# Expert tiles of 256 rows instead of 128, with stationary weights in both products

**Profiler page.** The page is one execution under the profiler, slowest core; times in us unless marked ns, Lnnn a source line. Parts: engine busy times, 40 slices in busy tenths (PEclk is TensorE's granted clock), DMA queues, the critical chain, the costliest instruction groups (busy, mean ns, idle before and its releaser), DMA issues.

```text
span 645.5 us, 8609 instructions
## 1 busy us (share of the span) xinstructions
PE 549.4 (85%) x2466; PEld 333.4 (52%) x2466; DVE 422.6 (65%) x819; ACT 253.7 (39%) x526; POOL 152.9 (24%) x144
## 2 busy tenths in 40 slices
PE   6899989999999999994999997334689575999992
PEld 2343344454444444451544443223689565999992
DVE  1124767977887887789779789975664332555550
ACT  0144434445444443442444444501534222455550
POOL 0000000000000000002888100000137777645452
PEclk9999989999999999996999999656879979999997
DMA  9959999999999999998699997830012222322210
GB/s 342 394 197 277 340 309 266 350 326 269 347 322 282 336 337 274 294 346 233 205 274 323 337 258 170 283 82 0 18 40 74 66 71 76 93 64 75 65 58 12
DMA packets 36733, 136.97 MB, mean 212 GB/s; under 512 B 6631, under 2 KB 17691, under 8 KB 34385
## 3 DMA queue, kind: packets, MB, share of 16 engines
q1 hardware_dynamic: 29552, 120.53, 60.8%
q0 software_dynamic: 4480, 8.87, 4.3%
q10 hardware_dynamic: 2656, 7.03, 3.0%
HBM read 121.72 MB, written 15.34 MB: 212 GB/s over the span
## 4 chain that ended last, share of the span: by engine, by line
PE 49%; DMA 22%; DVE 9%; POOL 7%; issue 5%; DVEq 3%; SPq 1%; ACT 1%; ACTq 1%; POOLq 0%
PE ps L333 23%; DMA ring<-x_main 14%; PE ps L475 7%; PE ps L485 6%; DMA bc_scratch<-bcs 5%; POOL expert_scratch L956 5%; PE ps L409 3%; POOL tokens_out L971 3%; DVEq L653 3%; DMA par<-late 2%; PE ps L377 2%; PE ps L398 1%; PE ps L341 1%; PE ps L372 1%; PE ps L417 1%
## 5 line engine op out<-in xcount | busy, mean ns | idle before, releaser
L333 PE MATMUL ps<-ring,wt 128*128 128x512 f32 x576 | 272.1, 609 | 12.0 <-DMA wt<-w_main 6.0
L333 PEld LDWEIGHTS ps<-ring,wt 128*128 128x128 f32 x576 | 105.3, 192 | 135.9 <-issue 115.3
L956 POOL DMA_INDIRECT expert_scratch<-hrow,slot x65 | 79.1, 1217 | 320.5 <-DVE slot L886 301.0
L971 POOL DMA_INDIRECT tokens_out<-ring x75 | 73.6, 981 | 162.7 <-DVE ring L931 148.8
L475 PE MATMUL ps<-xe,w1e 128*128 128x128 f32 x600 | 83.4, 284 | 0.0
L485 PE MATMUL ps<-ring,hid 128*128 x600 | 83.0, 283 | 0.0
L475 PEld LDWEIGHTS ps<-xe,w1e 128*128 128x128 f32 x600 | 77.0, 201 | 0.0
L485 PEld LDWEIGHTS ps<-ring,hid 128*128 128x128 f32 x600 | 75.7, 198 | 0.7 <-issue 0.2
L756 DVE TENSOR_TENSOR_SCAN dB<-dA,dB 128x2080 f32<-128x2080 f32 x16 | 71.9, 4492 | 1.5
L575 ACT ACTIVATE dA<-delta,acol 128x256 f32<-128x256 f32 x128 | 52.8, 494 | 30.2 <-DVE delta L768 30.2
L641 ACT ACTIVATE hid<-ps 128x512 f32<-128x512 f32 x75 | 44.8, 598 | 41.8 <-PE ps L475 41.7
(11 more groups left out here) (147 smaller groups left out, 463.1 us busy)
## 6 DMA issues: line engine op xcount, KB each, us to landing
ring<-x_main SPq DMA_DIRECT2D x96, 768.0 KB, 12.8
bcr<-bc_scratch SPq DMA_DIRECT2D x32, 1040.0 KB, 11.1
ring<-expert_scratch SPq DMA_DIRECT2D x75, 69.0 KB, 1.9
expert_scratch<-w1e ACTq DMA_DIRECT2D x10, 512.0 KB, 4.9
ring<-w SPq DMA_DIRECT2D x2, 1536.0 KB, 13.2
ring_rem<-x_rem SPq DMA_DIRECT2D x16, 96.0 KB, 15.9
tokens_out<-ring POOLq DMA_INDIRECT x75, 2.3
wt<-w_main ACTq DMA_DIRECT2D x6, 192.0 KB, 9.4
```

Source lines behind the costliest of these rows:

```text
L333: m = pe.matmul(psT[c % 2][:, :], wt[:, t, :], ring[:, t // SK, (t % SK) * CW:(t % SK + 1) * CW], start=(t == 0), stop=False)
L956: nc.gpsimd.indirect_dma_start(out=xsd, out_offset=bass.IndirectOffsetOnAxis(ap=slot[:, t:t + 1], axis=0), in_=hrow[:, t, :], in_offset=No ...
L971: nc.gpsimd.indirect_dma_start(out=out.rearrange("b l d -> (b l) d"), out_offset=bass.IndirectOffsetOnAxis(ap=x[:, O_TK:O_TK + 1].bitcast( ...
```

**Starting point.**

| What | Value |
|---|---|
| time, median of 3 runs | 650.6 us (646.48 to 650.9) |
| the profiled execution | 647.33 us, its span 645.5 us |
| busy: TensorE / VectorE / ScalarE / GpSimd | 549.4 / 422.6 / 253.7 / 152.9 us |
| TensorE busy, 500 to 510 us, granted clock | 6.35 of 10 us, 1.00 |
| TensorE busy, 580 to 600 us, granted clock | 20.00 of 20 us, 1.00 |
| GpSimd busy, 520 to 540 us | 15.40 of 20 us |
| VectorE busy, 580 to 600 us | 11.43 of 20 us |

**Task.**

```python
raw = jnp.einsum('bnd,de->bne', x, w_gating)          # x: layer-normed tokens
probs = jax.nn.softmax(raw, axis=-1)
idx1 = jnp.argmax(probs, axis=-1)                     # one expert of 6 for each token
...
xn = _layernorm(expert_in, gamma)
hidden = jax.nn.gelu(jnp.einsum('ebcd,edh->ebch', xn, w1), approximate=False)   # 128 -> 512
expert_out = jnp.einsum('ebch,ehd->ebcd', hidden, w2)                           # 512 -> 128
out = jnp.einsum('ebcd,bnec->bnd', expert_out, combine)
h = h + out
```

**Modification.** A tile has 256 rows, 21 and 22 of them in the two batches. Both products keep weights stationary and move 256 columns of tokens; the down product's result is therefore transposed, is copied out by ScalarE, and is transposed back on TensorE before the gate. VectorE copies both weight blocks of a tile. Ten loaded tiles and six gated ones have places; the work tiles of the expert stage lie in the buffer that the scan used. The second batch's routing and scatters stand in earlier steps, four scatters a step instead of two. The scan's product with C is made in place in `dB`.

```diff
+XR = 256
+NXB = [((t1 - t0) * 128 + E * (XR - 1)) // XR for t0, t1 in BATCH]
...
+NY = 6
...
+        xs_sb = flat_ring[:, o:o + 2 * NU * RW].rearrange("p (a t b) -> p a t b", a=NU, t=2)
+        flat_bc = bcr[:, :, :].rearrange("p a b -> p (a b)")
+        w1e = flat_bc[:, 0:2 * H].rearrange("p (q f) -> p q f", q=2)
+        w2e = flat_bc[:, 2 * H:4 * H].rearrange("p (q f) -> p q f", q=2)
...
+        psXi, psUp, psDn, psYo = ps[0:2], (ps_up[:, 0, :], ps_up[:, 1, :]), ps[7], ps[6]
...
+        RANKS_STEP = 3
...
             for a in range(NXT):
...
-                    sp.wait_ge(s_add[a % NU], 16 * (a // NU))
-                sp.dma_start(xs_sb[:, a % NU, :], xsd[a * 128:a * 128 + 128, :]).then_inc(s_xs[a % NU], 16)
+                    sp.wait_ge(s_add[a % NU], 32 * (a // NU))
+                sp.dma_start(xs_sb[:, a % NU, :, :], xs_v[a]).then_inc(s_xs[a % NU], 16)
...
 # TensorE, expert_step(s)
-                    pe.transpose(ps[a % 2][:, 0:128], xnr[:, a % 2, :], ident).then_inc(s_xp, 1)
+                    for t in range(2):
+                        m = pe.transpose(psXi[a % 2][:, t * 128:t * 128 + 128], xnr[:, a % 2, t, :], ident)
+                    m.then_inc(s_xp, 1)
                 a = s - 1
...
-                        m = pe.matmul(ps[2 + a % 2][:, c * 128:c * 128 + 128], w1e[:, a % 2, c * 128:c * 128 + 128],
+                        m = pe.matmul(psUp[a % 2][:, c * XR:c * XR + XR], w1e[:, a % 2, c * 128:c * 128 + 128],
                                       xe[:, a % 2, :], start=True, stop=True)
                     m.then_inc(s_up, 1)
                 a = s - 2
                 if 0 <= a < NXT:
-                    e = pe.value_load(texp[0:1, a:a + 1], min_val=0, max_val=(E - 1) * H)
                     pe.wait_ge(s_hid, a + 1)
-                    if a >= 2:
-                        pe.wait_ge(s_dn_out, a - 1)
+                    if a >= 1:
+                        pe.wait_ge(s_dn_out, a)
                     for c in range(4):
-                        m = pe.matmul(ps[4 + a % 2][:, 0:D], hid[:, a % 2, c * 128:c * 128 + 128],
-                                      w2_sb[:, ds(e + c * D, D)], start=(c == 0), stop=(c == 3))
+                        m = pe.matmul(psDn[:, 0:XR], w2e[:, a % 2, c * 128:c * 128 + 128], hid[:, a % 2, c, :],
+                                      start=(c == 0), stop=(c == 3))
                     m.then_inc(s_dn, 1)
+                a = s - 3
+                if 0 <= a < NXT:
+                    pe.wait_ge(s_dn_out, a + 1)
+                    if a >= 1:
+                        pe.wait_ge(s_ys, a)
+                    if a == RANKS_STEP - 2:
+                        pe.wait_ge(s_rank_out, 2)
+                    for t in range(2):
+                        m = pe.transpose(psYo[:, t * 128:t * 128 + 128], yt[:, a % 2, t * 128:t * 128 + 128], ident)
+                    m.then_inc(s_yp, 1)
...
 # ScalarE, expert_step(s)
+                a = s - 2
+                if 0 <= a < NXT:
+                    act.wait_ge(s_dn, a + 1)
+                    if a >= 2:
+                        act.wait_ge(s_yp, a - 1)
+                    nc.scalar.activation(yt[:, a % 2, :], psDn[:, 0:XR], ACT.Copy).then_inc(s_dn_out, 1)
...
 # VectorE
             def outputs(k):
                 dr()
-                nc.vector.tensor_tensor(hC[:, :], dB[:, :], bcr[:, k % 2, NS * FW:2 * NS * FW], ALU.mult).then_inc(s_hc, 1)
+                nc.vector.tensor_tensor(dB[:, :], dB[:, :], bcr[:, k % 2, NS * FW:2 * NS * FW], ALU.mult).then_inc(s_hc, 1)
...
             def weights(a):
                 e = dve.value_load(texp[0:1, a:a + 1], min_val=0, max_val=(E - 1) * H)
                 if a >= 2:
-                    dve.wait_ge(s_up, a - 1)
-                nc.vector.tensor_copy(w1e[:, a % 2, :], w1_sb[:, ds(e, H)]).then_inc(s_w1e, 1)
+                    dve.wait_ge(s_dn, a - 1)
+                nc.vector.tensor_copy(w1e[:, a % 2, :], w1_sb[:, ds(e, H)])
+                nc.vector.tensor_copy(w2e[:, a % 2, :], w2_sb[:, ds(e, H)]).then_inc(s_w1e, 1)
 
             def gated(a):
-                x = xs_sb[:, a % NU, :]
-                dve.wait_ge(s_dn, a + 1)
-                nc.vector.scalar_tensor_tensor(out=ys_sb[:, a % NU, :], in0=ps[4 + a % 2][:, 0:D], scalar=x[:, O_GA:O_GA + 1],
-                                               in1=x[:, 0:D], op0=ALU.mult, op1=ALU.add).then_inc(s_dn_out, 1)
+                dve.wait_ge(s_yp, a + 1)
+                if a >= NY:
+                    dve.wait_ge(s_add[(a - NY) % NU], 32 * ((a - NY) // NU + 1))
+                for t in range(2):
+                    x = xs_sb[:, a % NU, t, :]
+                    i = nc.vector.scalar_tensor_tensor(out=ys_sb[:, a % NY, t, :], in0=psYo[:, t * 128:t * 128 + 128],
+                                                       scalar=x[:, O_GA:O_GA + 1], in1=x[:, 0:D], op0=ALU.mult, op1=ALU.add)
+                i.then_inc(s_ys, 1)
...
-            for s in range(NXT + 3):
+            for s in range(NXT + 4):
+                if s == 2:
+                    route_mask(1)
                 if s == 3:
-                    route_mask(1)
-                if s == 5:
                     route_gate(1)
-                if s == 6:
+                if s == 4:
                     route_slots(1)
                     dr()
                 if s < NXT:
                     norm_rows(s)
                     weights(s)
-                if s >= 3:
-                    gated(s - 3)
+                if s >= 4:
+                    gated(s - 4)
...
 # GpSimd: store(a) issues two indirect stores of 128 rows
-                if a == 5:
+                if a == 2:
                     pool.wait_ge(s_route, 2)
-                if a >= 5:
-                    for t1 in range(t, min(t + 2, NT)):
+                if a >= 2:
+                    for t1 in range(t, min(t + 4, NT)):
                         scatter(1, t1)
```

More of the change, by code:

```diff
@@ L38 @@
 BATCH = [(0, 32), (32, NT)]
-NXB = [((t1 - t0) * 128 + E * 127) // 128 for t0, t1 in BATCH]
+XR = 256
+NXB = [((t1 - t0) * 128 + E * (XR - 1)) // XR for t0, t1 in BATCH]
 BASE = [0, NXB[0]]
@@ L125, in tower @@
         dB = sb("dB", [128, NS * FW])
-        hC = sb("hC", [128, NS * FW])
+        ys_sb = sb("ys", [128, NY, 2, D])
         zcls = sb("zcls", [128, 2, G, HB])
@@ L140, in tower @@
         texp = sb("texp", [1, NXT], I32)
[L141 to L146, removed]
+        fill_sb = sb("fill", [128, 1024], I32)
+        ps = [None if 2 <= i < 6 else ctx.enter_context(nc.psum_tensor(f"ps{i}", [128, 512], F32)) for i in range(8)]
+        ps_up = ctx.enter_context(nc.psum_tensor("ps_up", [128, 2, 1024], F32))
         psT = ps[0:2]
-        psX, psI, psZ, psB, psO, psR = ps[2:8]
-        xsd = nc.dram_tensor("expert_scratch", [NXT * 128, RW], F32).ap()
+        psX, psI, psZ, psB = (ps_up[:, i // 2, 512 * (i % 2):512 * (i % 2) + 512] for i in range(4))
+        psO, psR = ps[6:8]
+        xsd = nc.dram_tensor("expert_scratch", [NXT * XR, RW], F32).ap()
         bcd = nc.dram_tensor("bc_scratch", [2, 32, FW], F32).ap()
@@ L156, in tower @@
         o = 2 * E * H
[L157 to L161, removed]
+        assert o + 2 * NU * RW <= SLOTS * SK * CW
+        xs_sb = flat_ring[:, o:o + 2 * NU * RW].rearrange("p (a t b) -> p a t b", a=NU, t=2)
+        flat_bc = bcr[:, :, :].rearrange("p a b -> p (a b)")
+        w1e = flat_bc[:, 0:2 * H].rearrange("p (q f) -> p q f", q=2)
+        w2e = flat_bc[:, 2 * H:4 * H].rearrange("p (q f) -> p q f", q=2)
+        hid = flat_bc[:, 4 * H:8 * H].rearrange("p (q c f) -> p q c f", q=2, c=4)
+        xe = flat_bc[:, 8 * H:9 * H].rearrange("p (q f) -> p q f", q=2)
+        xnr = flat_bc[:, 9 * H:10 * H].rearrange("p (q t f) -> p q t f", q=2, t=2)
+        yt = flat_bc[:, 10 * H:11 * H].rearrange("p (q f) -> p q f", q=2)
+        psXi, psUp, psDn, psYo = ps[0:2], (ps_up[:, 0, :], ps_up[:, 1, :]), ps[7], ps[6]
+        fill = fill_sb[:, :]
+        NZ = -(-NXT * XR // 128 * RW // 1024)
         ident = cst[:, C_ID:C_ID + 128]
@@ L246, in tower @@
         s_dn_out = sem("s_dn_out")
+        s_yp = sem("s_yp")
+        s_ys = sem("s_ys")
         s_add = [sem(f"s_add{i}") for i in range(NU)]
@@ L310, in _ @@
                     sp.dma_start(w2_sb.rearrange("p (e c d) -> p (e c) d", e=E, c=H // 128), w2).then_inc(s_ew, 16)
+            xs_v = xsd.rearrange("(n t p) d -> n p t d", t=2, p=128)
             for a in range(NXT):
@@ L316, in _ @@
                 if a >= NU:
-                    sp.wait_ge(s_add[a % NU], 16 * (a // NU))
-                sp.dma_start(xs_sb[:, a % NU, :], xsd[a * 128:a * 128 + 128, :]).then_inc(s_xs[a % NU], 16)
+                    sp.wait_ge(s_add[a % NU], 32 * (a // NU))
+                sp.dma_start(xs_sb[:, a % NU, :, :], xs_v[a]).then_inc(s_xs[a % NU], 16)
             for i in range(NU):
-                sp.wait_ge(s_add[i], 16 * len(range(i, NXT, NU)))
+                sp.wait_ge(s_add[i], 32 * len(range(i, NXT, NU)))
         @block.tensor
```

(57 more changed lines are left out.)

**Effect.** Run time went up by 13.4%.

The changed kernel takes 738.5 us (median of 4 runs, 736.14 to 738.96) against 650.75 us before (median of 4): ratio 1.1337, 95% interval 1.1294 to 1.138, that is 88 us more. The profiled execution has a span of 737.2 us, 91.7 us above the span before.

The account below looks back on a forecast made before the run. The prediction took TensorE, held each step by VectorE's late copies, as the bound: stage start 453 us, 41 steps of 6.3 us (258), and 40 for routing, filling and draining, make 751 us (720 to 778); slower 0.90.

Parts of the forecast that it names:

- A new cycle between the engines: Expert stage: VectorE's copies for tile s wait for the down product of s-2 in that step; TensorE stands still 2.4 us.
- Through which wait: Expert stage: TensorE's transposes of s-3, in the single output bank, wait for the gate; the next normalise comes behind it too.
- The size of the step: Expert stage: 3.9 us of TensorE work and 2.4 us standing still; 6.2 us, taken as 6.3 for a sagging clock.
- VectorE's stretch: Two copies, two gates, two normalises while TensorE stands still: about 0.9 + 0.65 + 0.6, with 0.3 for hand-overs, 2.4 us.
- the sag of the clock: Expert stage: the step becomes a little more than 6.2 us where TensorE's clock sags; at 69% busy it was granted 0.90.
- The part outside the steps: Expert stage, outside the 41 steps: routing of the second batch (12 to 15 us), filling and draining add 40 us in all.
- TensorE's own work per tile: Expert stage, 256-row tile: sixteen passes 3.5 us, four transposes some 0.4 more, 3.9 us a tile.
- 0.22 us for a pass of 256 columns: Expert stage, TensorE: a 256-column pass takes about 0.22 us, set beside 0.47 us for 512 columns; sixteen are 3.5 us.
- TensorE's work grows a little with the larger tiles: Expert stage: 43 tiles of 3.9 us are 168 us against 142 before; only the fixed costs per tile shrink.
- GpSimd, with two stores and four scatters a step, stays within the six places for gated tiles: Expert stage: GpSimd's two stores and four scatters a step stay within the six gated buffers; no time given.
- a kernel whose copies do not hold TensorE: Alternative case, expert stage: 41 steps of 3.9 us plus 36 end at 649 us, no slower than before; within 1% had 0.06.
- The scan sums in place change nothing: Scan: making the sums in place changes nothing; no size given.

**Why the prediction was right.**

The forecast was 751 us (720 to 778), slower; 738.5 us was measured. The main cause of the 88 us is that VectorE's weight copies had two places in SBUF, the on-chip memory, and so had to wait for the down product that TensorE issues in the same step, with the gate and the next normalise queued behind them: TensorE waited for that chain in each step. With a third place for the weights, and nothing else changed, the kernel took 671.5 us, 67 us less.

Point by point:

- *A new cycle between the engines holds TensorE in each step.* Right. VectorE starts its copy 0.15 us after the down product ends (603.92 against 603.77), after 4.09 us of idling, and TensorE's transposes wait 1.57 us for the gate. The Trainium skill's page "Perfetto Trace Analysis" (section "Optimization Strategy") says that the same gap, repeated on the engine that should be saturated, can mean that there is not enough SBUF or PSUM (the memory of TensorE's output banks) for the next tile, by buffer count or tile sizes. The trace agrees: the 1.57 us recurred in the steady steps and went with one more buffer.
- *Through which wait.* The prediction named two, the single output bank and the normalise behind the copies. Both are there, and they run out together: behind the gate TensorE still has 0.41 us of transposes, which end at 605.76 us, and the normalise ends at 605.70. So the bank alone counts for nothing: with two output banks the kernel took 736.05 us, the wait having moved to the next transposes (1.77 us for the normalise). Taking away the wait for the normalise alone was not tried; with the gate and the normalise both ahead of the copies the kernel took 685.17 us. The Trainium skill's page "Perfetto Trace Analysis" (section "Matmuls") advises rotating independent matmul groups through different banks; that bought nothing here, because the second bank left VectorE's order as it was.
- *The size of the step.* Forecast 6.3 us, measured 5.88: this is the term that was mis-sized. VectorE's stretch was put at 2.4 us and took 1.99 from the end of the down product to the next step's transposes, since the records of one engine's instructions overlap: the two copies start 0.34 us apart though each is recorded with 0.42 or 0.43, and the two gates take 0.60 together where one alone had taken 0.35. And the sag of the clock did not come in the steady steps: it was granted at 1.00 from 494 to 718 us, also where TensorE was busy for 13.99 of 20 us, while the row that the sag was taken from has 0.90 with 13.78 of 20. (In the first steps, 456 to 494 us, with the routing, it was granted at 0.62 to 0.78, and three up products took 3.62 us; that lies in the part outside the steady steps.) Over 41 steps that is 41 x 0.42 = 17 us too much. The part outside the steps was slightly larger than assumed: 737.2 - 453 - 41 x 5.88 = 43 us, not 40.
- *TensorE's own work per tile, 3.9 us.* Right: with three places the step was 3.90 us. But its 0.22 us for a pass of 256 columns does not follow from the 0.47 us of a 512-column pass that stood beside it, whose half is 0.24 (4.2 us a tile); it is twice what a 128-column pass took before (0.89 us for eight), and the trace has eight passes of 256 columns in 1.73 us back to back.
- *TensorE's work grows a little with the larger tiles.* Right, and now sized. With the wait gone the kernel is still 20 us slower than before, and the spans (668.0 and 645.5 us) put it here: TensorE's last unbroken stretch starts at 558.96 us instead of 553.40 (5.6 us; GpSimd's scatters and stores set the pace up to there in both), its last down product ends at 654.26 us (652.29 + 1.97) instead of 634.01 (631.92 + 2.09), that is 95.3 us instead of 80.6 (14.7 us), and the rest is 2.2 us. A tile of 256 rows takes 3.90 us and two of 128 rows 3.78, so the larger tile saves nothing in itself; and with padding the stretch holds 24 up products of 256 rows, 6,144 rows, where it held 42 of 128, 5,376 rows.
- *GpSimd, with two stores and four scatters a step, stays within the six places for gated tiles, and so does not set the pace.* Right for the change as made: the steps were 5.88 us while it scattered. It does not hold at 3.9 us a step, and there the prediction missed: it put a kernel whose copies do not hold TensorE at 649 us, no slower than before, with 36 us outside 41 steps of 3.9. With the third place for the weights that kernel took 671.5 us, and the part outside is 668.0 - 453 - 41 x 3.9 = 55 us. GpSimd makes most of the difference: the five steps from 522.28 to 558.79 us, while it scattered, took 36.5 us in place of 19.5.
- *The scan sums in place change nothing.* Right: the product with C and the sums took 37.2 and 37.9 us, from 37.2 and 38.0.

**What to carry to other kernels.**

In a pipeline of fixed instruction order, ask of every wait in which step of the other engine it is released, and what stands behind it in its own queue: an engine that is less than a third busy (VectorE here: 66.7 of 220 us, 500 to 720 us) can set the pace if it is released late. Two waits that end together can hide each other; taking one away moves the idle time and not the end, so look for what they have in common, here the copies ahead of both. Ask of a larger tile which fixed costs per tile are exposed: here TensorE already ran back to back once the scatters were done, and padding to 256 rows gave it more to do.

**What the runs showed of the hardware.**

Waits on TensorE cost more than their length, in two ways. At the full clock the changed kernel shows 1.57 us of waiting a step, yet its step is 1.98 us longer than that with three places for the weights (5.88 and 3.90): back to back the next work starts 1.73 us after a product of eight passes and 0.22 us after a pair of transposes, while around the wait the records take 1.89 us and 0.41.

The other way is the clock, in one run. With 1.57 us of waiting a step, and with the 1.77 us of two output banks, the granted clock stayed at 1.00 in the steady steps; with one more copy on VectorE, 1.90 us of waiting, about a third of the up products ran near the lower level of 1.2 GHz (granted clock 0.53 from 616.6 to 619.8 us; 3.41 us for eight passes instead of 1.89), and 0.33 us more per step became 0.89 on average (36.3 us of span over 41 steps). The Trainium skill's page "TensorE: Matmul & The Clock Gate" (section "What's actually happening") describes a gate between 1.2 and 2.4 GHz that follows how busy TensorE has lately been. The trace agrees in that some of the products behind the 1.90 us waits take nearly twice the time; why it is about one in three, the runs do not show.
